# The six state additions of a row on VectorE behind the clearing of kv, in place of GpSimd

## What was changed

The six additions leave GpSimd's program and stand in DVE's, directly behind the clearing of kv and ahead of phiT of the next row. Their operands, sizes and semaphores stay. DVE no longer waits, ahead of the clearing, for the additions of the row before, since it makes them itself. The waits for the zeroed state and for the copies of the row before go along with the additions.

```diff
--- before.py
+++ after.py
@@ gpsimd
-                n = i - 1
-                if live(n):
-                    if n == 0:
-                        pool.wait_ge(zeros_ready, 4)
-                    pool.wait_ge(kv_ready, n + 1)
-                    wait(pool, state_in, G * DMA * n)
-                    for t in range(1, TT):
-                        if t > 1:
-                            pool.wait_ge(state_ready, ADDS * n + t - 1)
-                        nc.gpsimd.tensor_tensor(state[:, t, 0, :], kv[:, t - 1, 0, :], state[:, t - 1, 0, :],
-                                                ALU.add).then_inc(state_ready, 1)
-                    for b in range(1, NB):
-                        pool.wait_ge(state_ready, ADDS * n + TT - 2 + b)
-                        nc.gpsimd.tensor_tensor(state[:, :, b, :], kv[:, :, b, :], state[:, :, b - 1, :],
-                                                ALU.add).then_inc(state_ready, 1)
@@ vector
                     dve.wait_ge(kv_ps, n + 1)
-                    wait(dve, state_ready, ADDS * n)
                     nc.vector.tensor_tensor(kv[:, :, :, :].rearrange("p (k t) b n -> p k (t b) n", k=2),
...
                                             ALU.mult).then_inc(kv_ready, 1)
+                    if n == 0:
+                        dve.wait_ge(zeros_ready, 4)
+                    dve.wait_ge(kv_ready, n + 1)
+                    wait(dve, state_in, G * DMA * n)
+                    for t in range(1, TT):
+                        if t > 1:
+                            dve.wait_ge(state_ready, ADDS * n + t - 1)
+                        nc.vector.tensor_tensor(state[:, t, 0, :], kv[:, t - 1, 0, :], state[:, t - 1, 0, :],
+                                                ALU.add).then_inc(state_ready, 1)
+                    for b in range(1, NB):
+                        dve.wait_ge(state_ready, ADDS * n + TT - 2 + b)
+                        nc.vector.tensor_tensor(state[:, :, b, :], kv[:, :, b, :], state[:, :, b - 1, :],
+                                                ALU.add).then_inc(state_ready, 1)
```

## The program it belongs to

```python
kv = jnp.einsum('bhncd,bhnce->bhnde', phi_k, vh)
zk = phi_k.sum(axis=3)
S_prev = cumsum of kv over the chunks before this one      # 'state' in the kernel
Z_prev = cumsum of zk over the chunks before this one
A = jnp.where(tril, jnp.einsum('bhncd,bhnsd->bhncs', phi_q, phi_k), 0.0)
num = einsum(A, vh) + jnp.einsum('bhncd,bhnde->bhnce', phi_q, S_prev)
den = A.sum(-1) + jnp.einsum('bhncd,bhnd->bhnc', phi_q, Z_prev) + EPS
y = num / den[..., None]
x = layernorm(x + y @ Wp.T + bp)
x = layernorm(x + sigmoid(xr @ W_r.T) * (square(relu(xk @ W_k.T)) @ W_v.T))
```

## Baseline

| what | value |
|---|---|
| median of three runs | 270.03 us (269.18 to 271.45) |
| the profiled execution | 270.34 us, span in the trace 268.4 us |
| PE busy | 237.7 us (89%) |
| DVE busy | 178.6 us (67%), 472 instructions |
| POOL busy | 174.4 us (65%), 286 instructions |
| ACT busy | 166.1 us (62%) |
| chain that ended last | PE 74%, POOL 10%, issue 4%, DMA 3%, DVE 3%, SPq 3%, ACT 2% |
| mean granted TensorE clock | 0.985 |

### Profiler output for the unedited kernel

One profiled execution on the slowest core, in us unless ns is written; L12 is line 12 of the kernel. 1 busy time (PEld: TensorE's weight loads), 2 busy tenths in 40 slices (PEclk: granted clock), 3 DMA queues, 4 the chain that ended last, 5 costly groups with the idle time before them and its releaser, 6 DMA issues.

```text
span 268.4 us, 14860 instructions
## 1 busy us (share of the span) xinstructions
PE 237.7 (89%) x6439; PEld 177.8 (66%) x6439; DVE 178.6 (67%) x472; ACT 166.1 (62%) x309; POOL 174.4 (65%) x286
## 2 busy tenths in 40 slices
PE   3688898999999999999999999999999998976530
PEld 3456776677776868687777767676877776765320
DVE  6523657684766778585858577775858589697440
ACT  3543343757375676859494946758594938377842
POOL 7124444564775757676877767566878777868682
PEclk9999999999999999999999999999999999999985
DMA  4342433423332242424242243424242322320112
GB/s 114 87 124 61 110 86 94 116 66 90 76 92 69 68 135 74 123 65 132 62 136 62 83 120 85 124 57 131 59 136 62 104 46 67 88 80 18 39 40 78
DMA packets 33760, 23.20 MB, mean 86 GB/s; under 512 B 4000, under 2 KB 29600, under 8 KB 33696
## 3 DMA queue, kind: packets, MB, share of 16 engines
q1 hardware_dynamic: 33696, 22.27, 30.6%
HBM read 4.72 MB, written 4.19 MB: 33 GB/s over the span
## 4 chain that ended last, share of the span: by engine, by line
PE 74%; POOL 10%; issue 4%; DMA 3%; DVE 3%; SPq 3%; ACT 2%; POOLq 0%; ACTq 0%; DVEq 0%
PE banks L494 11%; PE banks L643 10%; PE banks L503 8%; PE banks L597 6%; PE banks L527 6%; PE banks L513 5%; PE banks L539 5%; PE banks L586 4%; PE banks L545 4%; PE banks L606 4%; PE banks L575 3%; PE banks L621 3%; POOL rstd L235 3%; PE banks L561 3%; PE banks L633 3%
## 5 line engine op out<-in xcount | busy, mean ns | idle before, releaser
L268 POOL TENSOR_TENSOR state<-kv,state 128x36 f32<-128x36 f32 x48 | 26.9, 560 | 50.1 <-DVE kv L440 47.5
L387 DVE TENSOR_TENSOR A_sb<-banks,causal 128x512 f32<-128x512 f32 x64 | 39.7, 683 | 19.6 <-PE banks L494 19.6
L494 PE MATMUL banks<-q_by_j,phiT 32*32 32x128 f32 x2048 | 35.5, 279 | 3.7 <-issue 1.9
L494 PEld LDWEIGHTS banks<-q_by_j,phiT 32*32 32x32 f32 x2048 | 23.6, 103 | 20.6 <-issue 17.9
L235 POOL TENSOR_TENSOR rstd<-var_eps,minus_half 128x4 f32<-128x4 f32 x32 | 34.0, 1062 | 2.7
L503 PEld LDWEIGHTS banks<-v_blocks,A_sb 128*32 128x32 f32 x2048 | 22.5, 109 | 18.2 <-issue 15.7
L290 ACT ACTIVATE x<-z,shift,rstd 128x128 f32<-128x128 f32 x64 | 26.3, 483 | 9.9 <-POOL z L279 8.6
L394 DVE BATCH_NORM_STATS2 stats<-z 128x6 f32<-128x128 f32 x128 | 27.8, 280 | 5.6 <-POOL z L279 5.0
L503 PE MATMUL banks<-v_blocks,A_sb 128*32 128x36 f32 x2048 | 28.8, 200 | 2.0 <-issue 1.6
L643 PE MATMUL banks<-xT,wT 128*128 128x512 f32 x64 | 30.3, 596 | 0.0
L418 DVE SCALAR_TENSOR_TENSOR mixed<-x1T,one_minus_mu,mu_x 128x512 f32<-128x512 f32 x16 | 12.8, 797 | 25.6 <-ACT mu_x L368 25.6
(11 more groups left out here) (65 smaller groups left out, 481.8 us busy)
## 6 DMA issues: line engine op xcount, KB each, us to landing
v_blocks<-v_blocks SPq DMA_DIRECT2D x64, 72.0 KB
state_bd<-state SPq DMA_DIRECT2D x64, 67.5 KB
x_sb<-in_L_attn_x SPq DMA_DIRECT2D x16, 256.0 KB, 3.2
q_by_j<-phiT SPq DMA_DIRECT2D x64, 64.0 KB, 1.9
out<-o_sb SPq DMA_DIRECT2D x16, 256.0 KB, 3.1
w_in<-in_L_attn_Wq SPq DMA_DIRECT2D x1, 64.0 KB, 2.6
w_in<-in_L_attn_Wk SPq DMA_DIRECT2D x1, 64.0 KB, 2.4
w_in<-in_L_attn_Wv SPq DMA_DIRECT2D x1, 64.0 KB, 2.2
```

The source lines that it names most:

```text
L268: nc.gpsimd.tensor_tensor(state[:, t, 0, :], kv[:, t - 1, 0, :], state[:, t - 1, 0, :], ALU.add).then_inc(state_ready, 1)
L387: nc.vector.tensor_tensor(A_sb[:, n % 2, g, :, :, :].rearrange("p t j q -> p (t j) q"), pA[:, g, :].rearrange("p (a q) -> p a q", q=C), ca ...
L494: last = mm(pA[C * b:C * b + C, g, J * C * t:J * C * t + J * C], phiT[rows, n % 2, 1, tok:tok + C], q_by_j[rows, n % 2, :, tok:tok + C], s ...
```

## Measured

The kernel now needs 0.91% more time.

With the additions on DVE the kernel takes 272.46 us (median of 20 runs, 270.71 to 274.34). The kernel before took 270.12 us in 20 runs of the same comparison. The ratio is 1.0091, with a 95% interval of 1.0068 to 1.0114: slower by 0.9%. The prediction said 268.5 us and a range that ended at 271.8 us. Each ratio is against runs of the kernel before in the same comparison.

A forecast was written before the change was run, and what follows sets the result against it. TensorE, busy for 89% of the span, was taken to bound the kernel. From 270.0 us, 1.8 us of shorter waits came off and 0.3 us for late masking was added: 268.5 us, between 265.8 and 271.8 us.

The forecast's parts named there:

- DVE's cost: On DVE, additions of 0.20 us (36 columns) and 0.31 us (144): 1.5 us for six, delaying later operations by 1.7 us.
- The state 2 us earlier: With the additions moved from GpSimd to DVE, the state is ready about 2 us earlier.
- The steady rows should keep their pace: In steady rows the masking ends at 163.07, TensorE wants it only at 163.81, so nothing is lost or won.
- The first and last rows as the place of a gain: Where the pipeline fills and drains, 1 to 2.5 of 2.7 us of TensorE's waits go; late masking gives back 0.3 us.
- The counter-case of the prediction: Additions costing 2.5 us make the masking reach TensorE: 0.25 us in 16 rows, about 274 us; slower by over 1%: 0.14.
- The rival that fell: In rows 4 to 13, DVE's load itself costs 1.4 us over the kernel before; from the experiments, no chance given.

## Looking back

### Why the prediction was wrong

The kernel became slower by 0.9% (1.0091, 1.0068 to 1.0114) where a gain of 1.5 us was forecast. The main cause in the steady rows: the six additions delay rk, DVE's product of the gate and the channel mix for an older row, by 1.73 us. rk reads the PSUM bank that TensorE's transposes of the next x write, and these had only 1.62 us of slack, so they start 0.25 us late and each of ten rows takes 14.63 us instead of 14.40. About as much is lost in rows 0 to 3, 14 and 15: with the additions of these six alone on DVE the kernel took 1.0050 of the time before (1.0022 to 1.0077), and by the trace TensorE waited there for the late masking of the scores.

- **DVE's cost: right.** The prediction put the six additions at an estimated 0.20 and 0.31 us each and the delay of what follows at 1.7 us. They measured 0.196 and 0.308 us (the usual one; the mean of 0.325 us has one addition of 1.12 us in it), and rk moved back by 1.73 us.
- **The state 2 us earlier: right.** It is ready 2.47 us after the clearing of kv starts, and was ready after 4.72 us.
- **"The steady rows should keep their pace": wrong, the step that failed.** The prediction checked one of the delayed operations, the masking of the scores, against TensorE's need of it. That one does have room: with the additions on DVE in rows 4 to 13, rk moved ahead of them and GpSimd's addition for z2 (rk plus x1) held back, the masking started 4.81 us after the clearing of kv, as late as in the change (4.78 us), the undisturbed rows took 14.39 to 14.41 us, and the kernel took 1.0006 of the time before (0.9973 to 1.0038). It did not check rk. TensorE's transposes of the next x write the PSUM bank that rk reads. In an undisturbed row before, rk ended 2.47 us after the start of the clearing and the transposes started at 4.09 us, a slack of 1.62 us. The delay of 1.73 us plus 0.15 us from rk's end to the first transpose exceeds it, and TensorE, to which the whole chain of such a row belonged before, starts them at 4.35 us. With the additions on DVE in rows 4 to 13 alone the kernel took 1.0053 of the time before (1.0015 to 1.0091), or 1.4 us longer. Ten rows at 0.23 us would be 2.3 us, which the interval (0.4 to 2.5 us) does not exclude. A part may be hidden by gaps that TensorE has anyway: in one row of the changed kernel the scores took 1.31 us instead of 1.07, and the transposes started at 4.35 us all the same.
- **The first and last rows as the place of a gain: wrong in the sum.** 1 to 2.5 us were to be won there and 0.3 us lost. With the additions on DVE in these six rows alone the kernel took 1.0050 of the time before (1.0022 to 1.0077), or 1.35 us longer. The waits of TensorE for q (1.8 us) and for the state (0.9 us) did go. But these rows give TensorE less work between the scores and the products that read the masked ones, and it waited 0.34 us in row 0 and 0.56 us in each of rows 14 and 15 for the masking. Row 0 took 12.37 us instead of 11.67, and row 14 took 13.50 us instead of 12.93, and both times came back within 0.03 us with the additions of the six rows alone on DVE, and with rk ahead of the additions and z2 held. Together the two differences are 1.27 us, near the 1.35 us. Rows 0 to 3 grew by 1.54 us together in the two profiled executions, but the kernels with a change in rows 4 to 13 alone took 51.07 and 51.09 us for them, against 49.98 us in the kernel before and 51.52 us in the changed one, so chance has a part in that sum. In row 3 the masking was 1.59 us later than before, 0.82 us of it because one of DVE's additions took 1.12 us instead of 0.31 beside GpSimd's k_act, which the prediction did not reckon with. In row 14 the end of the wait for the state (0.92 us) gained nothing: TensorE reached the state's products 0.43 us sooner, and DVE, behind with its own work, cleared the next kv 0.57 us later. That the late masking is the cause here is read from the trace; no run took it away by itself.
- **The counter-case of the prediction** (the slack eaten up, 0.25 us in each row, 274 us) came near the size per row (0.23 us measured) and had the wrong reader and sixteen rows for ten. It asked for additions that cost 2.5 us, while the ones measured, 1.5 us, were enough to reach rk's reader. The kernel did end within 1% of the time before, to which the prediction gave 0.61, but not for its reason: it expected a small gain at the ends there, and there were two small losses.
- **The rival that fell** is a cost of DVE's load as such. With rk ahead of the additions in all rows and GpSimd's addition for z2 held until DVE's second mixing was done, DVE did the same work, and the kernel was at 1.0016 of the time before (0.9985 to 1.0046).

Open: that last kernel still has its additions on DVE in the first and last rows, for which 1.0050 was measured apart. In its profiled execution rows 0 and 14 took 12.37 and 13.53 us, as in the changed kernel, so by the trace that loss is still there; the intervals of the two ratios overlap, and its size in the time isn't known. What makes TensorE's passing gaps wasn't looked into.

### What to carry to other kernels

Before work is put into an in-order engine's program, list every later operation of that engine up to its next idle time, and for each the first reader or the first writer of its buffer on the engine that bounds the kernel. The smallest slack counts, and it may belong to a buffer that is only waited for to be free. Take the slack in an undisturbed row: passing gaps make it look larger (1.53 us of idle time were read ahead of the masking in a disturbed row here, 0.98 us is what undisturbed rows have). When an order is changed on DVE, look at what it starts on GpSimd, and whether both then read SBUF at the same time.

### What the runs showed of the hardware that was not expected

Small additions on DVE and larger ones on GpSimd held each other up here when all read SBUF. In the kernel with rk ahead of the additions, a DVE addition of 36 columns that takes 0.196 us alone took 1.27 us beside GpSimd's z2 and the next one 0.96 us beside k_act. With z2 held back, the same group was at 0.65 us again and the kernel went from 1.066 to 1.0016 of the time before. The Trainium skill (SBUF — State Buffer, "Who interferes with whom") says that "A DVE instruction with two SBUF inputs contends with a GpSimd instruction that reads SBUF", and that whichever has the shared ports keeps them for its whole instruction. By that rule, the trace agrees: the second addition ended as z2 did, and the third as k_act did.

The other direction is there as well. GpSimd's z2 took 1.27 us in the kernel before and 1.72 us in the changed one, where it starts beside DVE's second mixing, the token shift that follows rk. And GpSimd's own six additions were not as slow as their 3.8 us looked: free ones took 0.26 and 0.49 us, 2.25 us for the six. The rest was one of up to 1.19 us beside phiT and one of up to 0.83 us beside the mixing. So part of what a move to DVE seemed to save was blocking, and not GpSimd's speed.
